# Last mixture of a two-layer perceiver: three blocks move through one-hot matmuls, the router is taken in halves

## What was changed

What it does, in the order of the program:

1. Constants: `cf` grows from 280 to 541 columns (tables `spill` and `owner`), all in the same DMA, the second one of SP's list. SP also zeroes the last block's part of `scratch_y`.
2. PE: `keep_clock(10, 1)` ahead of the last attention's first `norm_turn`; short `keep_clock` groups (2 or 3) between the last units, and 2, 10, 2, 2, 2 and 8 between the router's matmuls in place of the 45.
3. The seam's half 1 is done tile by tile: PE projects tile 2 and tile 3 into banks 3 and 6 with a semaphore each, DVE interleaves the two tiles' norms, POOL makes four one-tile roots.
4. The router goes half by half: logits, maxima and mask of half 0 stand ahead of those of half 1 on PE and DVE. The experts' sizes have a semaphore of their own (`count_ps`), counted before the last positions.
5. The slots: sizes are compared with a table (`spill`, 128x256) and summed, which replaces the chain of single-column additions; the owners of the last blocks (`f_bi`) are worked out behind the slots, behind the one-hots.
6. Blocks 0 and 1 are no longer loaded back: DVE makes one-hot matrices of slot against token (`one_hot`, 8 instructions of 128x128), and PE multiplies them with `xn` (`dispatch`), which gives the transposed block at once. The scatter stays, for all tokens; SP now loads blocks 2 to 4 and 5 to 10 back, and waits for the scatter ahead of its bias and weight loads.
7. Block 10 (the last) is not stored: its one-hots are transposed on PE inside the blocks' loop (behind j = 2), copied by DVE (at j = 3), and a last matmul for each token tile brings its rows to the tokens. The gather waits for the stores of blocks 0 to 9 only.
8. The tail: POOL adds each gathered tile to x, DVE adds the last matmul's tile, SP writes each tile out.

The diff, cut to its core:

```diff
@@ sync
+            sp.dma_start(scratch_y[(NBLK - 1) * P:NBLK * P, :], zero_f[:]).then_inc(m1["zeroed"], 16)
...
-            sp.wait_ge(m1["slot"], 2)
+            sp.wait_ge(m1["sent"], 16 * TT)
+            for i, (lo_, hi_) in enumerate(XG):        # XG = [(2, 5), (5, NBLK)]
+                sp.dma_start(xg[:, lo_:hi_, :], scratch_x[lo_ * P:hi_ * P, :]...).then_inc(xg_in[i], 16)
+            sp.wait_ge(m1["blocks"], 1)
             for j in range(E1, NBLK): ...
...
-            store(8, 10)
-            store(10, NBLK)
-            sp.wait_ge(m1["out"], 1)
-            sp.dma_start(out..., x[:]).then_inc(out_done, 16)
+            store(8, NBLK - 1)
+            for t in range(TT):
+                sp.wait_ge(m1["out"], t + 1)
+                sp.dma_start(out[t * P:(t + 1) * P, :], x[:, t, :]).then_inc(out_done, 16)
@@ gpsimd
-            pool.wait_ge(stored, 16 * 4)
+            pool.wait_ge(stored, 16 * 3)
             for t in range(TT): pool.indirect_dma_start(out=y_back[:, t, :], ...)
+            for t in range(TT):
+                pool.wait_ge(back[t], 16)
+                pool.tensor_tensor(x[:, t, :], x[:, t, :], y_back[:, t, :], ALU.add).then_inc(m1["added"], 1)
@@ vector
+            route(0)
+            route(1)
+            dve.wait_ge(m1["count_ps"], 1)
+            lk(dve.tensor_tensor(f_over, bc(bank(3, 8)...), cf[:, CF["spill"]:...], ALU.is_gt))
+            lk(dve.tensor_reduce(f_a, f_over..., AX.X, ALU.add))
             dve.wait_ge(m1["pos_ps"], 1)
...
+            def one_hot(j):
+                for t in range(TT):
+                    dve.tensor_scalar(oh[j][:, t, :], iota, f_s[:, t:t + 1], -float(P * j), ALU.subtract, ALU.is_equal).then_inc(m1["oh"], 1)
+            one_hot(0)
+            one_hot(1)
...
             block_turned(0)
             block_turned(1)
+            one_hot(NBLK - 1)
...
+                if j == 3:
+                    dve.wait_ge(m1["oht_ps"], 1)
+                    dve.tensor_copy(ohT, bank(5)...).then_inc(m1["oht"], 1)
-            dve.wait_ge(m1["back"], 16 * TT)
-            dve.tensor_tensor(x[:], x[:], y_back, ALU.add).then_inc(m1["out"], 1)
+            for t in range(TT):
+                dve.wait_ge(m1["added"], t + 1)
+                dve.wait_ge(m1["fin"], t + 1)
+                dve.tensor_tensor(x[:, t, :], bank((0, 5, 6, 7)[t], D), x[:, t, :], ALU.add).then_inc(m1["out"], 1)
@@ tensor
             project_out(TT - 1)
+            keep_clock(10, 1)
...
-            keep_clock(45, 5)
-            pe.wait_ge(m1["slot"], 2)
+            keep_clock(8, 7)
+            def dispatch(j):
+                for t in range(TT):
+                    pe.wait_ge(m1["oh"], TT * j + t + 1)
+                    for c in range(C):
+                        ins = pe.matmul(ps[:, 5 * j, c * P:(c + 1) * P], xn[:, t, c * P:(c + 1) * P], oh[j][:, t, :], ...)
+                ins.then_inc(m1["xg_ps"], 1)
-            turn_block(0)
-            up(0)
-            turn_block(1)
+            dispatch(0)
+            dispatch(1)
+            up(0)
...
+            pe.wait_ge(m1["y"], NBLK)
+            pe.wait_ge(m1["oht"], 1)
+            for t in range(TT):
+                pe.matmul(bank((0, 5, 6, 7)[t], D), ohT[:, t, :], y_f[:, NBLK - 1, :], start=True, stop=True).then_inc(m1["fin"], 1)
```

More of the change, by code:

```diff
@@ L275, in build @@
         w0_in = [sem(f"w0_in{i}") for i in range(4)]
-        m1 = sems("m1", "zero zeroed ln xt_ps xt log_ps mask pos_ps slot sent h_ps act y_ps y back out xg_ps xgt")
+        m1 = sems("m1", "zero zeroed log_ps mask count_ps pos_ps slot blocks oh sent h_ps act y_ps y added oht_ps oht fin out xg_ps xgt")
         w1_in = [sem(f"w1_in{i}") for i in range(WSLOTS)]
@@ L281, in build @@
         stored = sem("stored")
-        XG = [(0, 1), (1, 5), (5, NBLK)]
+        back = [sem(f"back{t}") for t in range(TT)]
+        tail = sems("tail", "o var rstd")
+        XG = [(2, 5), (5, NBLK)]
         xg_in = [sem(f"xg_in{i}") for i in range(len(XG))]
@@ L1198, in _, with tile_out @@
[L1198 to L1202 removed]
+            def tile_out(t):
+                dve.wait_ge(half[1]["bias"], BIASED["1a"])
+                dve.wait_ge(tail["o"], t - 1)
+                lk(dve.tensor_tensor(un[:, t, :], bank(3 if t == 2 else 6, D), xb[:, t, :], ALU.add))
@@ new lines, in _, with logits, positions @@
+            wg = w("g", 0, E1)
+            def logits(h):
+                head_done("X", "m1", h)
+                for t in range(2):
+                    ins = mm2(ps[:, 4 + h, t * 8:(t + 1) * 8], lambda c: xnT[:, c, (2 * h + t) * P:(2 * h + t + 1) * P], lambda c: wg(c))
+                ins.then_inc(m1["log_ps"], 1)
+            def positions(t):
+                for k in range(t + 1):
+                    ins = pe.matmul(ps[:, 2, 64 + t * 8:64 + (t + 1) * 8], upper_b if k == t else ones_b, f_mb[:, k, :],
+                                    start=(k == 0), stop=(k == t), skip_group_check=True)
+                return ins
@@ L1770, in _ @@
             pe.wait_ge(m1["mask"], 1)
[L1771 to L1774 removed]
+            positions(0)
+            positions(1)
+            keep_clock(2, 7)
+            pe.wait_ge(m1["mask"], 2)
             for k in range(TT):
[L1776 removed]
```

180 lines of the change are left out of this document (108 added, 72 removed).

## What the kernel has to compute

```python
# _L1_attn: out = attention(layernorm(x)) @ Wout.T + bout; returns _layer_norm(xn + out, gamma, beta), added to x
def _L1_ffn_ref(x, Wg, bg, W1, b1, W2, b2):       # x is the layernorm of the residual, 512 tokens x 256
    gates = softmax(xt @ Wg + bg, axis=-1)
    sel = argmax(gates, axis=-1)                  # one expert of 8 for each token
    for e in range(8):
        h = gelu(xt @ W1[e] + b1[e], approximate=False)   # 256 -> 1024
        ye = h @ W2[e] + b2[e]                            # 1024 -> 256
        out = where((sel == e)[:, None], ye, out)
x = x + _L1_ffn_ref(_layernorm(x), ...)
```

## Baseline

| | |
|---|---|
| median of three runs | 593.62 us (591.01 to 596.86) |
| the profiled execution | 592.52 us, of which span 590.7 us |
| mean granted TensorE clock | 0.948 of full speed |
| busy share of the span | PE 89%, PEld 62%, DVE 55%, ACT 51%, POOL 20% |
| chain that ended last | PE 68%, issue 17%, DVE 7%, POOL 3%, DMA 2%, ACT 2% |
| last attention's units, up to | about 457 us |
| seam and router, up to the slots | about 457 to 482.7 us |
| scatter, load back, first transpose | 482.7 to 495.1 us |
| 11 blocks of experts | 495.1 to 577.6 us |
| store, gather, add, output | 577.6 to 590.7 us |

### Its profile

How to read it: one execution, slowest core, us unless ns; L and a number is a source line. 1 busy time by engine, 2 the same in 40 slices (tenths; PEclk the granted TensorE clock), 3 DMA queues, 4 the chain that set the end, 5 groups by cost and what they waited for, 6 DMA issues and landing times.

```text
span 590.7 us, 15099 instructions
## 1 busy us (share of the span) xinstructions
PE 526.8 (89%) x6392; PEld 368.1 (62%) x6392; DVE 322.3 (55%) x662; ACT 300.4 (51%) x511; POOL 119.6 (20%) x209
## 2 busy tenths in 40 slices
PE   3999999689999997899999999998798486999990
PEld 2757676346666664446677776765566344999990
DVE  5353763526666665768999898981466440111101
ACT  1346576636666662468888788786153101333330
POOL 5105304703333333500000000000600220000002
PEclk9999999989999999999999999999699577999996
DMA  8906505214555543700000000001700005589612
GB/s 321 388 12 222 215 3 168 95 58 125 157 149 152 150 150 113 270 2 3 2 4 3 4 3 2 4 4 30 259 1 3 0 28 138 209 287 313 227 47 80
DMA packets 35586, 65.02 MB, mean 110 GB/s; under 512 B 3296, under 2 KB 25184, under 8 KB 35136
## 3 DMA queue, kind: packets, MB, share of 16 engines
q1 hardware_dynamic: 33536, 61.56, 31.7%
q10 hardware_dynamic: 1600, 1.45, 0.8%
q0 software_dynamic: 384, 1.05, 0.5%
HBM read 60.05 MB, written 4.00 MB: 108 GB/s over the span
## 4 chain that ended last, share of the span: by engine, by line
PE 68%; issue 17%; DVE 7%; POOL 3%; DMA 2%; ACT 2%; SPq 0%; POOLq 0%; DVEq 0%; ACTq 0%
PE ps L1539 10%; PE ps L1262 9%; PE ps L1648 8%; PE ps L1616 8%; PE ps L1561 7%; PE ps L1662 6%; PE ps L1363 4%; PE ps L1240 2%; PE ps L1376 2%; PE ps L1389 2%; PE ps L1343 2%; DVE region L1084 1%; PE ps L1287 1%; DMA ctx64T<-in_ctx64T 1%; PE ps L1257 1%
## 5 line engine op out<-in xcount | busy, mean ns | idle before, releaser
L1084 DVE TENSOR_REDUCE region<-ps 128x1 f32<-128x512 f32 x192 | 124.1, 687 | 19.3 <-PE ps L1616 19.3
L774 ACT ACTIVATE region<-ps 128x1024 f32<-128x1024 f32 (+1 forms) x112 | 105.9, 963 | 19.7 <-PE ps L1648 19.2
L1616 PE MATMUL ps<-ctx_kT,region 96*32 96x512 bf16 x768 | 82.0, 383 | 2.6 <-DVE region L1084 1.8
L1648 PE MATMUL ps<-region,ctx_kT 98*32 98x512 bf16 x832 | 72.5, 381 | 0.5 <-ACT region L752 0.4
L1662 PE MATMUL ps<-region,ctx_v 128*32 128x128 f32 (+1 forms) x1664 | 70.1, 272 | 0.0
L1539 PE MATMUL ps<-region 128*128 128x512 f16 x264 | 63.6, 385 | 0.9 <-ACT ctx_kT L561 0.8
L1662 PEld LDWEIGHTS ps<-region,ctx_v 128*32 128x32 f32 (+1 forms) x1664 | 56.7, 109 | 9.5 <-issue 0.3
L827 ACT ACTIVATE region<-ps,ctx_v 128x128 f32<-128x128 f32 x88 | 25.1, 368 | 73.4 <-PE ps L1262 73.4
L486 POOL TENSOR_TENSOR region<-region 128x512 f32<-128x512 f32 x33 | 38.2, 1157 | 73.9 <-ACT region L717 72.5
L1561 PE MATMUL ps<-region 128*128 128x256 bf16 x396 | 48.7, 273 | 2.4 <-DVE region L1036 2.4
L1561 PEld LDWEIGHTS ps<-region 128*128 128x128 bf16 x396 | 38.5, 98 | 14.3 <-DVE region L1036 3.5
(11 more groups left out here) (212 smaller groups left out, 832.5 us busy)
## 6 DMA issues: line engine op xcount, KB each, us to landing
region<-in_w SPq DMA_DIRECT2D x15, 1024.0 KB, 7.6
region<-in_ctxT SPq DMA_DIRECT2D x8, 1601.0 KB, 7.3
region<-gates SPq DMA_DIRECT2D x32, 256.0 KB, 3.5
ctx_kT<-in_w SPq DMA_DIRECT2D x7, 1024.0 KB, 7.6
region<-in_moe SPq DMA_DIRECT2D x33, 192.0 KB, 2.4
attn_weights<-in_wall SPq DMA_DIRECT2D x1, 2152.0 KB, 23.7
slots_x<-zeros SPq DMA_DIRECT2D x1, 1408.0 KB, 12.2
ctx_v<-in_b2row SPq DMA_DIRECT2D x1, 1024.0 KB, 4.9
```

The source lines that it names most:

```text
L774: act.activation(probs[u % NP_][:, 0:512 * n_keys], ps[:, pr:pr + n_keys, :].rearrange("p b n -> p (b n)"), ACT.Exp).then_inc(mq["exp"], 1)
L1084: ins = dve.tensor_reduce(mp[g % 2][:, j // 3, j % 3:j % 3 + 1], bank(4 + n % 2), AX.X, ALU.max)
L1616: ins = pe.matmul(ps[32 * i:32 * i + 32, at, :], QT[0:KQ, b, h + i // 2, 32 * (i % 2):32 * (i % 2) + 32], kT[0:KQ, b, 512 * c:512 * c + 51 ...
L1648: ins = pe.matmul(ps[32 * c:32 * c + 32, 2 * (u % 2) + i, :], kT[0:KQ2, b, k * P + 32 * c:k * P + 32 * c + 32], QT[0:KQ2, b, 8 * r:8 * r + ...
```

## On the chip

The kernel now needs 3.9% less time.

| | before | after |
|---|---|---|
| median | 593.25 us (591.01 to 596.86, 4 runs) | 570.31 us (566.56 to 571.24, 4 runs) |
| ratio, 95% interval | | 0.961, 0.958 to 0.964 |
| the profiled execution, its span | 592.52, 590.7 | 570.37, 568.2 |

The prediction was right: 572.5 was forecast, with 567.5 to 578.5 as range, and the change makes the kernel 3.9% faster. The page of the changed kernel first: busy time, share of the span and number of instructions of each engine, then the chain that ended last.

A forecast was written before the change was run, and what follows sets the result against it. TensorE bounds the long middle, so gains lie only in seams where engines wait; 0.35 - 0.6 - 1.7 - 5.5 - 9.2 + 0 + 0.6 - 4.2 = -20.25, 592.52 to 572.3, stated 572.5 us, range 567.5 to 578.5.

The forecast's parts named there:

- start: At the program's start, 134 KB more constants in the full queues delay the first product: +0.35 us.
- ten unread matmuls, last attention: Ahead of the last attention, they let the 32 products start warm: -0.6 us, bounds +0.5 and -1.2.
- seam, `y_turn` to `xn`: Half 1 of the last attention, by tiles with its projection at the upper clock level: `xn` sooner, -1.7 us.
- `xn` to `f_s`: Router up to the slots, by halves with a shorter DVE chain, lower clock level: 7.4 against 12.97 us, -5.5.
- `f_s` to the second `up`: From the slots on, one-hot dispatch at the upper clock level replaces scatter and load: 9.5 against 18.71 us, -9.2.
- wait for block 2, loop: No wait charged ahead of block 2; one-hot transposes and the switch in the blocks' loop add 0.6 us.
- last `y_f` to the end: At the tail, an earlier gather and adds by tile: -4.2 us, -3 to -5.
- the kept clock: Rival: clock never lost in router and dispatch; router -6.9, dispatch -10.8, block 2 wait +0.8: 570.1 us; chance 0.22.
- The late clock: Rival: clock comes back only within the first block, dispatch 14.0 instead of 9.5: 576.8 us; chance 0.20.
- held each other up: Rival: DVE's one-hots and POOL's scatter issues delay each other, block 2 waits 3.3: 575.6 us; chance 0.08.

The follow-up runs named there:

- c_after: The changed kernel run again without an edit, as yardstick; 569.49 us, ratio 0.962.
- e_no10: The changed kernel without the ten unread matmuls ahead of the last attention; 570.13 us, ratio 0.963.
- e_halves: The changed kernel with half 1 of the seam projected, normed and scaled as a half again, unread matmuls kept; 568.54 us, ratio 0.962.
- e_noclock: The changed kernel without the unread matmuls of seam and router, the ten ahead of the last attention kept; 569.36 us, ratio 0.963.
- e_chain: The changed kernel with the old chain of fourteen small DVE instructions for the spill counts; 570.66 us, ratio 0.964.
- e_clock21: The changed kernel with 21 unread matmuls instead of ten ahead of half 1's `xn`; 567.12 us, ratio 0.959.
- e_loadback: The changed kernel with blocks 0 and 1 scattered and loaded back again, 45 unread matmuls as before; 574.14 us, ratio 0.969.
- e_biasfirst: The changed kernel with SP's six bias loads ahead of the wait for the scatter; 569.49 us, ratio 0.960.
- e_storeall: The changed kernel with the last block stored and gathered like the others, without its one-hots and last matmuls; 569.69 us, ratio 0.964.
- e_best: The changed kernel with the tables in their own later load, 21 unread matmuls instead of ten, and a tail without POOL; 565.7 us, ratio 0.955.

## Looking back

### Why the prediction was right, point by point

| step | forecast | traces |
|---|---|---|
| start | +0.35 | S1 at 119.9 against 120.2: not seen |
| ten unread matmuls, last attention | -0.6 | S3-S4 34.4 against 35.2: -0.8 |
| seam, `y_turn` to `xn` | -1.7 | 12.67 to 10.58: -2.1 |
| `xn` to `f_s` | -5.5 | 12.97 to 7.40: -5.6 |
| `f_s` to the second `up` | -9.2 | 18.71 to 7.78: -10.9 |
| wait for block 2, loop | +0.6 | 76.41 to 76.66: +0.25 |
| last `y_f` to the end | -4.2 | 13.07 to 9.10: -4.0 |

The five steps behind S4 make -22.3 where -20.0 was forecast, and S4-end shows 143.6 to 121.3. The stages ahead of them give and take 2 us by the execution and came out at -0.2 in all. (The spans differ by 22.5 us and the executions by 22.15, since the time around the span was 2.2 and not 1.8.)

- **The start.** The full queue at the head of the program was read rightly. That a late first product is a late end is not borne out: after and c_after have it 1.4 us apart, and S1 0.3 apart the other way. Whether 0.35 or nothing is lost stays open, since S1 wanders by 3 us.
- **The ten unread matmuls.** I had priced them at 4.3 us, at the lower level; in after they took 2.32, at the upper one, and left PE idle ahead of both groups of transposes. The sum's -0.6 lies inside what the executions show, nothing to -1.7. The last attention's 0.8 is no proof of them: e_no10 has the same 34.5 without them.
- **The seam.** The size was close, the split was not. I had let DVE begin at 460.46 and finish in 7.35 us; it began at 460.19 and took 7.07. The prediction put the gain down to the projection's clock level. That level is enough (e_halves) but not needed (e_noclock): what counts is that DVE no longer waits for the whole projection at the lower level.
- **The router.** 7.4 was forecast and 7.40 measured, with the level lost as I took it: transposes 1.09, logits 1.87, mask at 5.30 where 5.33 was forecast, two wide instructions of 0.42. e_chain prices the shortened DVE chain at 1.86, and e_clock21 the level at 1.34, where 1.4 was given.
- **From the slots to the second `up`.** The term that was mis-sized. The mechanism held, dispatch directly behind the unread matmuls, then `up` at the upper level. But I let the eight unread matmuls run at the lower level (0.43 each, to `f_s` + 1.8), and the level came back at 474.0 while they ran: they took 2.38 and the dispatch began at `f_s` + 0.5, which is 1.3 of the 1.7 us won; the other 0.4 is that the dispatch took 3.59 to the start of `up(0)`, and this 3.65, where 3.84 was forecast for each. To take the upper level only from the dispatch on was one step too late. And not all of the 10.9 is the dispatch: e_loadback gives it 7.4.
- **The wait for block 2** was 0, but for less reason than given. PE came at `f_s` + 11.3, sooner than the + 13.3 of the forecast; had the scatter landed at + 9.26 as before it would have waited some 1.5 us, as e_biasfirst does. I had carried the 9.26 over from the earlier trace rows and missed that it contained the bias loads beside it; two errors that cancelled.
- **The loop** is 0.35 us better than the +0.6; without the one-hots of the last block (e_storeall) the same way is 76.23, so they cost 0.43 and the rest of the loop is 0.2 shorter than before, for a reason that was not looked for.
- **The end** was 9.1 for 9: POOL's four adds, all behind its four issues, stand on the path (DVE waits 0.25 for each), and e_best shows the 0.6 that this order costs.
- **The range.** Its ends do not follow from the bounds that they name. Those of seam and end are 1.2 and 0.8 downwards, 2.0 and not 2.6, and the end's is 1.2 upwards, not 1.7: 568.1 to 578.0. The measured 570.3 lies inside both.

Of the rivals, the kept clock (570.1) gave the nearest number but not the mechanism: the level was lost for 6.8 us and came back early. e_clock21 shows the case itself. The late clock did not come; e_noclock, the nearest to it, takes 9.25 us from `f_s` to the second `up`, where that rival had 14.0 and the forecast 9.5, since the level came back inside the dispatch.

POOL and DVE hardly held each other up, neither beside eight one-hots (0.206 each, issues 0.96 to 1.36) nor beside twenty-four: an issue of 1.0 us grew by 0.1, and the landing came 0.15 later. The sum needed nothing for it. The Trainium skill ("SBUF — State Buffer", SBUF: two separate sides) says that GpSimd cannot write a DMA's descriptors while DVE runs an instruction in a two-port mode. No trace here shows whether the one-hots ran in such a mode, so these runs neither bear the rule out nor contradict it. The earlier trace rows with its memset stays as the one place where a `tensor_scalar` was held. Why the one is held and the other isn't was not tried.

### What to carry to other kernels

When data must go through memory to change its layout and only the first consumers wait for it, make their pieces on the matmul engine by one-hots and let the transfer run behind them; here this took 7.4 us off a way of 15.2, and a transfer so moved must be costed with what ran beside it before and what will now. Put the work that follows a series of DMA issues on an engine that isn't issuing (0.6 us here). Split a program at marks that all variants share and compare the stage that was edited, since 1.5 us of clock level elsewhere can pass for a gain.
